# The maximum over hidden channels: magnitudes written by ScalarE and maxima of chunk pairs on VectorE, in place of one strided reduction

**Profiler page.** One profiled execution on the slowest core, in us unless ns is written; L12 is line 12 of the kernel. 1 busy time (PEld: TensorE's weight loads), 2 busy tenths in 40 slices (PEclk: granted clock), 3 DMA queues, 4 the chain that ended last, 5 costly groups with the idle time before them and its releaser, 6 DMA issues. The chain is left out here.

```text
span 185.5 us, 2216 instructions
## 1 busy us (share of the span) xinstructions
PE 136.7 (74%) x736; PEld 111.2 (60%) x736; DVE 133.5 (72%) x266; ACT 80.9 (44%) x137; POOL 85.5 (46%) x97
## 2 busy tenths in 40 slices
PE   7957999884695999995999299199349825920951
PEld 5746778664573678883676297089249714910930
DVE  0044132079449489797499998988999999989892
ACT  0649440228401821565491135459526634671120
POOL 4001008999209544082537099072919145029190
PEclk9999999999589999998799659969957985585599
DMA  5999980000000000000000000000200001100003
GB/s 181 271 273 405 301 220 17 0 0 0 4 0 2 2 4 0 0 0 0 2 0 4 0 0 0 0 0 2 65 4 0 0 0 31 43 2 0 4 25 98
DMA packets 4567, 9.07 MB, mean 49 GB/s; under 512 B 910, under 2 KB 3340, under 8 KB 4428
## 3 DMA queue, kind: packets, MB, share of 16 engines
q1 hardware_dynamic: 4256, 8.70, 15.9%
q10 hardware_dynamic: 300, 0.23, 0.6%
HBM read 7.71 MB, written 1.21 MB: 48 GB/s over the span
## 5 line engine op out<-in xcount | busy, mean ns | idle before, releaser
L477 PE MATMUL pair<-linT,xT 128*111 128x256 f32 (+1 forms) x132 | 31.8, 397 | 2.8 <-ACT xT L674 2.8
L477 PEld LDWEIGHTS pair<-linT,xT 128*111 128x111 f32 (+1 forms) x132 | 23.5, 182 | 9.4 <-ACT xT L674 3.4
L387 POOL TENSOR_TENSOR z<-x_flat,s_row 128x666 f32<-128x666 f32 (+1 forms) x12 | 17.9, 1521 | 18.4 <-ACT s_row L752 18.4
L711 ACT ACTIVATE y<-pair,cb_sb,cw_sb 128x333 f32<-128x333 f32 (+2 forms) x32 | 17.4, 598 | 15.8 <-PE pair L519 15.8
L322 POOL TENSOR_TENSOR rstd<-var,minus_half 111x3 f32<-111x3 f32 x8 | 7.8, 973 | 29.3 <-DVE var L856 29.3
L519 PE MATMUL pair<-xq_hi,w1T 128*128 128x334 f32 (+2 forms) x64 | 19.2, 392 | 2.3 <-DVE xq_lo L919 2.3
L519 PE MATMUL pair<-xq_lo,w1T 128*128 128x334 f32 (+2 forms) x64 | 17.5, 364 | 0.0
L931 DVE SCALAR_TENSOR_TENSOR y<-pair,cw_sb,y 128x324 f32<-128x324 f32 (+2 forms) x32 | 15.1, 510 | 2.9 <-ACT x_flat L722 2.5
L843 DVE TENSOR_TENSOR h<-pair,pos_sb 111x256 f32<-111x256 f32 (+1 forms) x11 | 4.5, 405 | 17.6 <-PE pair L477 17.6
L519 PEld LDWEIGHTS pair<-xq_hi,w1T 128*128 128x128 f32 x64 | 14.4, 258 | 3.0 <-DVE xq_lo L919 2.6
L879 DVE RECIPROCAL krec<-ksum 128x333 f32<-128x333 f32 (+2 forms) x8 | 15.8, 1988 | 0.0
(11 more groups left out here) (115 smaller groups left out, 297.3 us busy)
## 6 DMA issues: line engine op xcount, KB each, us to landing
x_flat<-in_x_dram SPq DMA_DIRECT2D x6, 576.0 KB, 13.3
z<-in_L_ffn_w_dram SPq DMA_DIRECT2D x1, 1024.0 KB, 13.8
y<-in_L_ffn_w_dram SPq DMA_DIRECT2D x1, 1024.0 KB, 17.0
out_dram<-o_sb SPq DMA_DIRECT2D x10, 96.0 KB, 1.7
lin_sb<-in_L_tok_W_lin_dram SPq DMA_DIRECT2D x1, 768.0 KB, 4.9
wk_sb<-in_L_attn_Wk_dram SPq DMA_DIRECT2D x1, 256.0 KB, 10.6
wv_sb<-in_L_attn_Wv_dram SPq DMA_DIRECT2D x1, 256.0 KB, 10.8
wq_sb<-in_L_attn_Wq_dram SPq DMA_DIRECT2D x1, 256.0 KB, 11.6
```

Of the source, the lines that this page charges most:

```text
L387: nc.gpsimd.tensor_tensor(z_of[f][:, 2 * i:2 * i + 2, :], act_of[f][:, 2 * i:2 * i + 2, :], s_row[:, :T[f]].unsqueeze(1).to_broadcast([P, ...
L477: last = nc.tensor.matmul(ps[:n, j % 2, :D], xT[:, k, FIRST[g] * L + t0:FIRST[g] * L + t0 + n], linT[:, k, :], start=(k == 0), stop=(k == ...
L711: nc.scalar.activation(y(f)[:, k, :], pair(("f1", f, i))[:, b, :T[f]], ACT.Identity, bias=cb_sb[:, k:k + 1], scale=cw_sb[:, k, 1:2]).then_ ...
```

**Old kernel.**

- median of 3 runs: 187.35 us (186.16 to 187.49)
- the profiled execution: 187.49 us, its span 185.5 us
- TensorE matmul busy: 136.7 us (74%)
- VectorE busy: 133.5 us (72%)
- ScalarE busy: 80.9 us (44%)
- GpSimd busy: 85.5 us (46%)
- granted TensorE clock, mean: 0.871 of full speed

**Task.**

```python
def act_quant(x):
    scale = 127.0 / jnp.clip(jnp.max(jnp.abs(x), axis=-1, keepdims=True), 1e-05)
    return jnp.clip(jnp.round(x * scale), -128, 127) / scale

def _L0_ffn_ref(x, w1, conv_w, conv_b, w2):
    h = bit_linear(x, w1)                       # 256 -> 1024 channels, x quantised by token
    h = depthwise_conv1d(h.transpose(0, 2, 1), conv_w, conv_b)
    h = jax.nn.silu(h.transpose(0, 2, 1))
    return bit_linear(h, w2)                    # act_quant(h): a maximum over 1024 channels for each token
...
h = _L0_tok_ref(x, L0_tok_W_lin, L0_tok_b_lin, L0_tok_class_token, L0_tok_position_embeddings)
h = h + _L0_attn_ref(_layernorm(h, axis=-1), L0_attn_Wq, L0_attn_Wk, L0_attn_Wv, L0_attn_Wc)
h = h + _L0_ffn_ref(_layernorm(h, axis=-1), L0_ffn_w1, L0_ffn_conv_w, L0_ffn_conv_b, L0_ffn_w2)
```

**Patch.** ScalarE writes the magnitudes of each activated chunk pair into the buffer `z` of the group, which is free until `scale_hidden` writes it (`magnitudes`). VectorE takes the maximum of the pairs with tensor_tensor in a tile `hpair` of two chunks (three instructions of two chunks each), and then of its two halves (one instruction). The reduction with a stride and the version in two halves are dropped. In `hidden_scales`, the reductions of a group whose tiles are all full become one instruction.

```diff
@@ -167,7 +167,7 @@
         act_h = channels("act_h", KH, fp32, x_flat[:, 2 * KD * TM:(2 * KD + KH) * TM], TM)
         hmax = sb("hmax", [P, TM])
 
-        hmax_a = kv_sb(SIZES.index(max(SIZES)))[:, 0, :]
+        hpair = sb("hpair", [P, 2, TM])
         amax2 = sb("amax2", [R, NTM])
         amc2 = sb("amc2", [R, NTM])
         inv2 = sb("inv2", [R, NTM])
@@ -223,9 +223,9 @@
                              "step2_ok", "rep_ok", "row_ok"))
         z_ok, q2_ok, out_ok, mv_init = sem("z_ok"), sem("q2_ok"), sem("out_ok"), sem("mv_init")
         busy_ok = sem("busy_ok")
-        tap2_ok, tap2_added, zv_ok, regrouped, gate_ok, hmaxh_ok, down_ok, last_ok = (
+        tap2_ok, tap2_added, zv_ok, regrouped, gate_ok, hpair_ok, abs_ok, down_ok, last_ok = (
             sem(n) for n in (
-            "tap2_ok", "tap2_added", "zv_ok", "regrouped", "gate_ok", "hmaxh_ok", "down_ok", "last_ok"))
+            "tap2_ok", "tap2_added", "zv_ok", "regrouped", "gate_ok", "hpair_ok", "abs_ok", "down_ok", "last_ok"))
 
         def emptied(key):
 
@@ -731,6 +731,13 @@
                 nc.scalar.activation(act_of[f][:, 2 * i:2 * i + 2, :], y(f)[:, 2 * i:2 * i + 2, :],
                                      ACT.Silu).then_inc(silu_ok, 1)
 
+            def magnitudes(f, i):
+                act.wait_ge(silu_ok, f * (KH // 2) + i + 1)
+                if 1 <= f < G - 1:
+                    act.wait_ge(q2_ok, KH // 2 * (f - 1) + i + 1)
+                nc.scalar.activation(z_of[f][:, 2 * i:2 * i + 2, :], act_of[f][:, 2 * i:2 * i + 2, :],
+                                     ACT.Abs).then_inc(abs_ok, 1)
+
             def scale_down(f):
 
                 act.wait_ge(step2_ok, f + 1)
@@ -800,27 +807,38 @@
                         conv_middle(f, i)
                         if g == G - 1 and i >= 1:
                             silu(f, i - 1)
+                        if g == G - 1 and i >= 2:
+                            magnitudes(f, i - 2)
                 if g + 1 < G:
                     keys(g + 1)
                     if f >= 0:
                         for i in range(KH // 2):
                             silu(f, i)
+                            if i >= 1:
+                                magnitudes(f, i - 1)
+                        magnitudes(f, KH // 2 - 1)
                     if e >= 0:
                         scale_down(e)
 
+            magnitudes(G - 2, 2)
             scale_tokens(G - 1)
             silu(G - 2, 3)
             collect_hi(G - 1)
+            magnitudes(G - 2, 3)
             scale_down(G - 3)
             conv_middle(G - 1, 0)
             conv_middle(G - 1, 1)
             silu(G - 1, 0)
             conv_middle(G - 1, 2)
+            magnitudes(G - 1, 0)
             silu(G - 1, 1)
             conv_middle(G - 1, 3)
             scale_row(G - 2)
+            magnitudes(G - 1, 1)
             silu(G - 1, 2)
+            magnitudes(G - 1, 2)
             silu(G - 1, 3)
+            magnitudes(G - 1, 3)
             scale_row(G - 1)
             scale_down(G - 2)
 
@@ -941,32 +959,33 @@
                                                               yv[:, k, :, :L - 1], ALU.mult, ALU.add)
                 last.then_inc(conv_ok, 1)
 
-            def largest(f, k0, k1, to):
-
-                dve.wait_ge(silu_ok, f * (KH // 2) + k1 // 2)
-                return nc.vector.tensor_reduce(to, act_of[f][:, k0:k1, :].rearrange("p k t -> p t k"), AX.X, ALU.max,
-                                               apply_absolute_value=True)
-
-            def hidden_max(f):
+            def hidden_pairs(f, i):
+
+                m = hpair[:, :, :T[f]]
+                if i == 1 and f >= 1:
+                    dve.wait_ge(hmax_ok, f)
+                dve.wait_ge(abs_ok, f * (KH // 2) + i + 1)
+                if i > 1:
+                    dve.wait_ge(hpair_ok, f * (KH // 2 - 1) + i - 1)
+                nc.vector.tensor_tensor(m, z_of[f][:, 0:2, :] if i == 1 else m, z_of[f][:, 2 * i:2 * i + 2, :],
+                                        ALU.max).then_inc(hpair_ok, 1)
+
+            def hidden_max(f, i0=1):
+                for i in range(i0, KH // 2):
+                    hidden_pairs(f, i)
                 if f >= 1:
                     dve.wait_ge(max_ps, f)
-                largest(f, 0, KH, hmax[:, :T[f]]).then_inc(hmax_ok, 1)
-
-            def hidden_max_first(f):
-
-                largest(f, 0, KH // 2, hmax_a[:, :T[f]]).then_inc(hmaxh_ok, 1)
-
-            def hidden_max_second(f):
-                dve.wait_ge(max_ps, f)
-                largest(f, KH // 2, KH, hmax[:, :T[f]]).then_inc(hmaxh_ok, 1)
-                dve.wait_ge(hmaxh_ok, 2 * (f - G + 3))
-                nc.vector.tensor_tensor(hmax[:, :T[f]], hmax[:, :T[f]], hmax_a[:, :T[f]], ALU.max).then_inc(hmax_ok, 1)
+                dve.wait_ge(hpair_ok, (f + 1) * (KH // 2 - 1))
+                nc.vector.tensor_tensor(hmax[:, :T[f]], hpair[:, 0, :T[f]], hpair[:, 1, :T[f]],
+                                        ALU.max).then_inc(hmax_ok, 1)
 
             def hidden_scales(f):
                 dve.wait_ge(max_ps, f + 1)
                 ps = pair(("scale", f))
-                for j, (t0, n) in enumerate(TILES[f]):
-                    last = nc.vector.tensor_reduce(amax2[:n, j:j + 1], ps[:n, 0, j * P:(j + 1) * P], AX.X, ALU.max)
+                whole = all(n == R for _, n in TILES[f])
+                for j0, j1, n in [(0, NT[f], R)] if whole else [(j, j + 1, n) for j, (_, n) in enumerate(TILES[f])]:
+                    last = nc.vector.tensor_reduce(amax2[:n, j0:j1], ps[:n, 0, j0 * P:j1 * P].rearrange(
+                        "p (j c) -> p j c", c=P), AX.X, ALU.max)
                 last.then_inc(am2_ok, 1)
                 dve.wait_ge(am2_ok, f + 1)
                 nc.vector.tensor_scalar(amc2[:, :], amax2[:, :], EPS_Q, 1.0 / QMAX, ALU.max, ALU.mult).then_inc(amc2_ok, 1)
@@ -1083,16 +1102,15 @@
             conv_sides(G - 2, 2)
             token_scales(G - 1)
             conv_sides(G - 2, 3)
-            hidden_max_first(G - 2)
+            hidden_pairs(G - 2, 1)
             collect_lo(G - 1)
-            hidden_max_second(G - 2)
+            hidden_max(G - 2, 2)
             conv_sides(G - 1, 0)
             conv_sides(G - 1, 1)
             hidden_scales(G - 2)
             conv_sides(G - 1, 2)
             conv_sides(G - 1, 3)
-            hidden_max_first(G - 1)
-            hidden_max_second(G - 1)
+            hidden_max(G - 1)
             quantise_hidden(G - 2, 0, 2)
             hidden_scales(G - 1)
             quantise_hidden(G - 2, 2, KH // 2)
```

**Effect.** Run time went up by 1.6%.

The changed kernel takes 190.27 us as a median of 12 runs (188.76 to 192.61), the kernel before 187.71 us (185.72 to 189.6) beside it: a ratio of 1.0156, with a 95% interval of 1.0108 to 1.0204. The changed kernel is slower by about 2.9 us. The profiled execution took 190.9 us, with a span of 189.1 us and a mean granted clock of 0.841.

A forecast was written before the change was run, and what follows sets the result against it. VectorE was taken to bound the kernel from 92 us on. Terms -1.1 + 1.0 - 0.7 were overridden by the last group's alternation, about +0.8, less some 0.2: forecast 187.9 us, between 185.3 and 190.0.

The forecast's parts named there:

- VectorE's work falls by about 7 us: All four groups: maxima of about 3.0 us replace a 4.72 us reduction, 1.7 us less per group; little reaches the end.
- The third step loses about 1 us: Third step: ScalarE's magnitude passes push the token chain back by about 2.8 us, so VectorE waits; loss about 1 us.
- The second step gains 1.1 us: Second step: the token chain has more room than in the third, so VectorE's shorter work gains 1.1 us.
- The last-but-one group gains 0.7 us: Last-but-one group: it gains 0.7 us.
- The last group's maxima alternate with GpSimd: Last group: maxima alternate with GpSimd's 1.45 us pieces, end near 173.0 instead of 171.88; tail moves 1.1 us, summed as +0.8.
- The 0.2 us for the merged scale reductions: Scale reductions merged into one instruction: some 0.2 us taken off the sum.
- the rival of the prediction: Last maxima slip between GpSimd's instructions, reciprocals hide the token chain: some 3 us survive, end 184.4 us; faster by over 1%: 0.2.

**Why the prediction was wrong.**

The prediction was 187.9 us, within 1% of the kernel before, with a range up to 190.0 and a chance of 0.25 for slower by over 1%. Measured were 190.27 us, 1.56% slower.

**The main cause.** Four instructions with two inputs in SBUF replaced one reduction with one input, and in this kernel's traces such an instruction and one of GpSimd hold each other up, where the reduction didn't. With the magnitudes still written by ScalarE but the strided reductions kept on VectorE, the kernel took 183.78 us, 0.982 of the kernel before (0.969 to 0.994); with the maxima of pairs in place of the reductions it is 1.0156 of it. The lead of 1.8% isn't shown to be the passes' doing: in the profiled executions it is 1.8 us, and 2.15 us were gained in a part of the second step whose order of VectorE and GpSimd changes between executions (below); the changed kernel has this gain too. The step from the one to the other has the kernel's loss in it: in the profiled executions it adds 1.95 us from the scan of the second step to its token remainder (`xq_lo`, what is left of the tokens when their part `xq_hi` is taken off), 0.65 us ahead of the last group's maxima and 1.63 us from there to the last output (2.40 less 0.77). In the last group the wait on GpSimd is shown directly: with GpSimd's multiplications beside them cut to two tokens, the same maxima lasted 2.98 us instead of 6.59. With that cut in both kernels they stand 0.5 points apart instead of 1.56, which says little by itself, as the intervals of the two ratios (0.9835 to 0.9993 and 0.9762 to 0.9966) overlap widely. The Trainium skill, in "SBUF — State Buffer", section "Who interferes with whom", says that a VectorE instruction with two SBUF inputs contends with a GpSimd instruction that reads SBUF, and that tensor_reduce never does on this chip; these traces agree, with 1.70 us for the reduction beside GpSimd's multiplications and 1.57 us for a maximum that takes 0.61 us alone.

**VectorE's work falls by about 7 us: mis-sized.** Its busy time fell by 3.1 us (133.5 to 130.4), and 2.3 us of that were roundings that happened to run undisturbed (below). The hidden maxima themselves took 17.7 us where they had taken 19.3: 0.7, 0.9 and 1.5 us less in the first three groups and 1.5 us more in the last. They were priced at their undisturbed time, 0.84 us for 666 elements; in the last group one took 1.57 us and two took 3.52 us, each for 444 elements.

**The third step loses about 1 us through the passes of ScalarE, which delay the tokens: right in size, in part right in cause.** It lost 1.23 us from its scan to its token remainder. Counted from the scan, the tokens reached ScalarE's `xq_hi` 2.78 us later than before, as forecast (2.8). But the passes put ScalarE's scaling off by only 1.67 us of it; 0.90 us came from GpSimd's additions to the outputs, which stand ahead of the tokens in its queue and took 3.00 us beside VectorE's maxima, where they had taken 2.10. That was no term of the prediction. With the passes alone the step lost 1.20 us, with the additions at 2.10 us; there VectorE waited 0.76 us for the last Silu, which the passes had also put off, and 0.34 us for the transposed maxima. So the two losses are nearly equal but made up differently.

**The second step gains 1.1 us: the step that failed.** It gained 0.30 us over all and lost 1.92 us up to its token remainder. The prediction priced only VectorE's queue and gave this step "more room". But the transposed maxima stand in TensorE's queue behind the transposes of the tokens and behind an embedding of 12 matmuls. ScalarE's passes put GpSimd's rounding of the tokens off from 1.78 to 3.89 us behind the scan. With the reductions kept the rounding was put off as far, but took 1.40 us where the kernel before had taken 2.41 (its first instruction ran into VectorE's second scan), and half of the delay was made up; beside the maxima it took 2.40 us, as long as before, and the whole 2.1 us stayed. TensorE waited 1.39 and 0.49 us for these tokens, and the embedding then took 4.44 us at a mean granted clock of 0.59, that is mostly at 1.2 GHz, where it took 2.76 us at 2.4 GHz with the reductions kept and 2.75 us in the kernel before. VectorE, done with its maxima at 101.30 us, waited 2.37 us. The passes alone cost nothing there: from the scan of the second step to its token remainder that kernel took 10.57 us, the kernel before 10.60. What the maxima add to that can be read only from the two traces: 1.0 us in the rounding that GpSimd was held up, 1.7 us in the embedding at the lower clock, less what the queues had to spare. The slow embedding came only with the passes and the maxima together: 4.44, 4.08 and 4.23 us in three such executions, 2.75 or 2.76 us in five others. No run changed the clock alone.

**What hid part of it.** The rest of the second step was 2.22 us shorter than before, which the prediction had no term for, and that too is a meeting of VectorE and GpSimd. VectorE's four rounding instructions took 1.58 us instead of 3.90, and GpSimd's two normalisations 2.62 us instead of 1.10. In the kernel before, VectorE's first rounding took 2.77 us and ended only behind GpSimd's normalisations and the addition after them; in the changed kernel GpSimd's second normalisation took 2.08 us and ended only behind all four roundings. Of the seven other profiled executions, four had the order of the changed kernel; one of these was the kernel before with its third group's GpSimd work cut, a cut that lies behind this place. So this gain is no firm property of the change; without it the profiled loss would be larger by about as much.

**The last-but-one group gains 0.7 us: wrong.** Its maxima are shorter, 3.83 us against 5.34, but VectorE now waited 1.55 us for `xq_hi`. It came there 1.5 us earlier, and, counted from the third step's token remainder, `xq_hi` came 1.0 us later. The two magnitude passes ahead of the token scaling put that scaling off by 0.27 us only; GpSimd's rounding of the tokens took 1.73 us beside the first maximum, where it had taken 0.95. It was 1.73 us in all five profiled executions with maxima of pairs in this group, and 0.94 or 0.95 us in the three without. From the third step's token remainder to the last group's maxima the kernel gained 0.20 us in all.

**The last group's maxima alternate with GpSimd: right in mechanism and length, wrong in start.** The forecast was that they wait for GpSimd's multiplications in turn. By its sum they start 0.8 us earlier than before, at 166.2 us, and by the alternation they end at 173.0, which makes 6.8 us; they lasted 6.59. But they started 1.4 us later than before, not 0.8 earlier, and ended at 174.99. GpSimd's multiplications grew from 5.79 to 6.92 us as well. Putting this group alone back to the reduction brought back about 1.5 us (ratio 1.0076 against 1.0156, with intervals that overlap) and, in its profiled execution, 2.12 us from these maxima to the last output.

**The sum.** The gains of 1.1 and 0.7 us, both from VectorE's own work, were the terms that did not come; the losses of 1.0 us in the third step and of the alternation did. In the profiled executions the second step changed by -0.30 us in all (+1.92 and -2.22), the third up to its token remainder by +1.23, the way on to the last group by -0.20 and the rest by +2.16; another 0.66 us lies ahead of all this. The forecast's own addition has a slip too: its alternation moved the tail by 1.1 us, but the sum took +0.8 for it and gave no reason. With 1.1 it would have come to about 188.3 us. The 0.2 us for the merged scale reductions came about: they took 0.25 us less. Putting only the first two groups back brought the kernel to 1.0004 of the kernel before (0.9916 to 1.0091), and the rival of the prediction, that some 3 us of saved work survive, needed maxima that GpSimd leaves alone.

**What to carry to other kernels.**

Before a reduction on VectorE is turned into tensor_tensor maxima, look at what GpSimd does at that time: here the reduction, which reads one tensor, ran beside it at its full speed, the maxima didn't, and both engines lost. Price such a change by the queue of the other engine too, above all where GpSimd works on the path that VectorE waits for next. Work taken off a busy engine is worth nothing if the next wait of that engine ends on a chain that the change makes longer.

**What the runs showed of the hardware.**

- The strided reduction took 4.72 us for 2,664 elements per partition and 1.70 us for 888: 1.70 ns for each further element read. The undisturbed maximum took 0.84 us for 666 results and 0.61 for 444: 1.04 ns for each further result.
- Where VectorE and GpSimd meet, either can be the one that is held up, and for more than one instruction of the other: VectorE's four roundings and GpSimd's two normalisations took 3.90 and 1.10 us in one order, 1.58 and 2.62 us in the other, with the same instructions. In the second case GpSimd's second normalisation took 2.08 us, until the fourth rounding was done.
- ScalarE's magnitude passes were not disturbed by VectorE's maxima: two passes of 666 elements took 1.39 us beside them, and 1.39 us where the reductions were kept.
- GpSimd is held up by the maxima as well: its three additions took 3.00 us beside them and 2.10 us beside the reduction. VectorE's scan did it too: a rounding instruction of GpSimd that started during the scan took 1.48 us, the two behind it 0.48 us each.
- TensorE's mean granted clock was 0.59 of full speed in the 4.2 us after waits of 1.39 and 0.49 us, and 1.00 after one wait of 1.13 us in the kernel with the reductions kept.
